# A graph layer on one core: VectorE's one-hots two score groups ahead, its column addition in four pieces, one source one-hot in eight moved from GpSimd to ScalarE

### Which function is being tuned?

```python
q = inputs @ Wq + bq
k = inputs @ Wk + bk
v = inputs @ Wv + bv
att = jax.nn.softmax(jnp.einsum('bmc,bnc->bmn', q, k), axis=-1)
att = att / (EPS_STAB + jnp.sum(att, axis=1, keepdims=True))
out = v * jnp.sum(att, axis=1)[..., None]
...
xw = x @ W
...
out = jax.ops.segment_sum(msg, d, num_segments=n_nodes)
```

### What does the change do?

Three things are altered. VectorE makes the code one-hots of group g+2 rather than g+1 ahead of group g's maximum. Its column addition of the tile before is cut into the four parts of the exponentials, and part 0 to 3 stands between the one-hots and the maximum of groups 4 to 7. In every fourth window (four of a tile's 16) ScalarE makes two source one-hots, with one more Square and a Relu twice as wide, and GpSimd makes one instead of two. The counting of degrees moves from after groups 3 and 6 to after groups 0 and 2.

```diff
         at += RING * CHUNKS * CODES // 2
         ctile = regionB[:, at:at + NP].bitcast(F16).rearrange("p (b t n) -> p b t n", b=2, t=T)
         at += NP
-        squares = regionB[:, at:at + P].bitcast(F16).rearrange("p (b n) -> p b n", b=2)
-        ON_ACT, ON_POOL, ON_DVE = (0,), (1, 2), (3,)
+        squares = regionB[:, at:at + 2 * P].bitcast(F16).rearrange("p (b s n) -> p b s n", b=2, s=2)
+        ON_DVE = (3,)
+        LEAD = 2
+
+        def on_act(u):
+            return (0, 1) if u % 4 == 0 else (0,)
+
+        def on_pool(u):
+            return (2,) if u % 4 == 0 else (1, 2)
 
         def column(table, t, u, q):
 
...
                 def source_squares(t, u):
                     n = t * WPT + (u + 1)
                     act.wait_ge(att_low, n)
-                    act.activation(squares[:, u % 2], col16[:, 0:P], ACT.Square, bias=column(low, t, u, ON_ACT[0]),
-                                   scale=-1.0).then_inc(att_square, 1)
+                    for q in on_act(u):
+                        ins = act.activation(squares[:, u % 2, q], col16[:, 0:P], ACT.Square, bias=column(low, t, u, q),
+                                             scale=-1.0)
+                    ins.then_inc(att_square, 1)
 
                 def source_onehots(t, u):
                     n = t * WPT + (u + 1)
                     act.wait_ge(att_square, n)
                     act.wait_ge(att_count, n)
-                    act.activation(lowhot[:, u % RING, ON_ACT[0]], squares[:, u % 2], ACT.Relu, bias=ones[:],
+                    n = len(on_act(u))
+                    act.activation(lowhot[:, u % RING, 0:n], squares[:, u % 2, 0:n], ACT.Relu, bias=ones[:],
                                    scale=-1.0).then_inc(att_low, 1)
 
                 def windows(t, b, between):
...
 
                     n = t * WPT + (u + 1)
                     wait_apart(pool, att_count, n, passed)
-                    for q in ON_POOL:
+                    for q in on_pool(u):
                         ins = pool.tensor_scalar(lowhot[:, u % RING, q], col16[:, 0:P], column(low, t, u, q),
                                                  None, ALU.is_equal)
                     ins.then_inc(att_pool, 1)
...
 
                     g, j = divmod(i, WIN)
                     at = slice(g * SUBS, (g + 1) * SUBS)
+                    if i > 0:
+                        dve.wait_ge(att_found, i)
                     dve.tensor_scalar(matches, distance[:, at].rearrange("p r e -> p (r e)"), float(j), None, ALU.is_equal,
                                       ALU.add, accum_out=found[:, g, j:j + 1]).then_inc(att_found, 1)
 
...
 
                     dve.wait_ge(att_acc, t + 1)
                     for g, (a, n) in enumerate(GROUPS):
-                        if g < NG - 1 or t < T - 1:
+                        if g < NG - LEAD or t < T - 1:
                             for v in range(WPG):
-                                code_onehots(t, (g + 1) * WPG + v)
+                                code_onehots(t, (g + LEAD) * WPG + v)
+                        if t > 0 and g >= NG - NQ:
+                            add_columns(t - 1, 1 - b, g - (NG - NQ))
                         dve.wait_ge(att_s, t * NG + (g + 1))
                         dve.tensor_scalar(score[:, b, a:a + n], ps[:, 2 + g % SB, 0:n], 1.0, None, ALU.mult, ALU.max,
                                           accum_out=mx[:, b, g:g + 1]).then_inc(att_sc, 1)
...
                     dve.tensor_tensor(soft[:, b, 2:3], rowbias[:, one], soft[:, b, 1:2], ALU.subtract
                                       ).then_inc(att_nb, 1)
 
-                def add_columns(t, b):
-                    dve.wait_ge(att_e, t * NQ + NQ)
-                    dve.tensor_reduce(soft[:, b, 3:4], rowsums[:, b], AX.X, ALU.add).then_inc(att_rz, 1)
-                    dve.wait_ge(att_rz, t * 3 + 1)
-                    dve.reciprocal(soft[:, b, 4:5], soft[:, b, 3:4]).then_inc(att_rz, 1)
-                    dve.wait_ge(att_rz, t * 3 + 2)
-                    dve.tensor_tensor(soft[:, b, 4:5], soft[:, b, 4:5], rowmask[:, t:t + 1], ALU.mult
-                                      ).then_inc(att_rz, 1)
-                    dve.wait_ge(att_rz, t * 3 + 3)
-                    dve.wait_ge(att_acc, t + 2)
-                    dve.scalar_tensor_tensor(out=acc, in0=score[:, b], scalar=soft[:, b, 4:5], in1=acc,
-                                             op0=ALU.mult, op1=ALU.add).then_inc(att_acc, 1)
+                def add_columns(t, b, part):
+                    if part == 0:
+                        dve.wait_ge(att_e, t * NQ + NQ)
+                        dve.tensor_reduce(soft[:, b, 3:4], rowsums[:, b], AX.X, ALU.add).then_inc(att_rz, 1)
+                        dve.wait_ge(att_rz, t * 3 + 1)
+                        dve.reciprocal(soft[:, b, 4:5], soft[:, b, 3:4]).then_inc(att_rz, 1)
+                        dve.wait_ge(att_rz, t * 3 + 2)
+                        dve.tensor_tensor(soft[:, b, 4:5], soft[:, b, 4:5], rowmask[:, t:t + 1], ALU.mult
+                                          ).then_inc(att_rz, 1)
+                        dve.wait_ge(att_rz, t * 3 + 3)
+                        dve.wait_ge(att_acc, t + 2)
+                    a, n = PARTS[part]
+                    ins = dve.scalar_tensor_tensor(out=acc[:, a:a + n], in0=score[:, b, a:a + n], scalar=soft[:, b, 4:5],
+                                                   in1=acc[:, a:a + n], op0=ALU.mult, op1=ALU.add)
+                    if part == NQ - 1:
+                        ins.then_inc(att_acc, 1)
 
                 dve.memset(acc, 0.0).then_inc(att_zero, 1)
                 dve.wait_ge(att_zero, 1)
                 dve.sem_inc(att_acc, 2)
                 g_split(0, 0)
                 g_split(1, 1)
-                for u in range(WPG):
+                for u in range(LEAD * WPG):
                     code_onehots(0, u)
                 row_maximum(0, 0, lambda g: None)
                 for t in range(1, T - 1):
...
                     def midway(g):
                         if g == 1:
                             g_split(t + 1, 1 - b)
-                        if g == NG // 2:
-                            add_columns(t - 1, 1 - b)
-                        if g in (3, 6) and (t - 1) * 2 < QW * WIN:
-                            count_degrees((t - 1) * 2 + (g == 6))
+                        if g in (0, 2) and (t - 1) * 2 < QW * WIN:
+                            count_degrees((t - 1) * 2 + (g == 2))
                     if t == T - 4:
                         dve.wait_ge(att_degout, 32)
                         dve.tensor_scalar(deg[:], deg[:], 1.0, None, ALU.add).then_inc(att_deg, 1)
...
                         dve.tensor_reduce(missed[:, 0:1], deg[:], AX.X, ALU.add).then_inc(recount_sum, 1)
                     row_maximum(t, b, midway)
                 link = chain(dve, dve_steps)
-                row_maximum(T - 1, 1, lambda g: add_columns(T - 2, 0) if g == NG // 2 else None)
+                row_maximum(T - 1, 1, lambda g: None)
                 dve.wait_ge(dinv_ready, 1)
                 row_factors(link)
                 dve.wait_ge(recount_all, 1)
                 link(dve.tensor_scalar(missed[0:1, 1:2], ps[0:1, 0, 0:1], float(E + NP), None, ALU.not_equal))
                 dve.tensor_copy(recount[0:1], missed[0:1, 1:2]).then_inc(recount_flag, 1)
-                add_columns(T - 1, 1)
+                for part in range(NQ):
+                    add_columns(T - 1, 1, part)
                 link(dve.memset(cs[:], 0.0))
                 last = N - (T - 1) * P
                 for bank in range(-(-T // K)):
```

### What did one profiled run look like?

The page is one execution under the profiler, slowest core; times in us unless marked ns, Lnnn a source line. Parts: engine busy times, 40 slices in busy tenths (PEclk is TensorE's granted clock), DMA queues, the critical chain, the costliest instruction groups (busy, mean ns, idle before and its releaser), DMA issues. The chain is left out here.

```text
span 2113.6 us, 37108 instructions
## 1 busy us (share of the span) xinstructions
PE 1921.0 (91%) x11577; PEld 990.5 (47%) x11582; DVE 1449.3 (69%) x4482; ACT 826.4 (39%) x2167; POOL 952.1 (45%) x1289
## 2 busy tenths in 40 slices
PE   7577899999999999999789999999999999999965
PEld 4333555555555555555444444444444444444422
DVE  8798699999999999989832432332333466666677
ACT  1322577777777777777712011111111000000037
POOL 2155788898888888889600000000000122222223
PEclk9699999999999999999999999999999999999989
DMA  7133011100111111111111111111211233333369
GB/s 245 45 125 119 30 39 39 39 37 22 39 38 39 39 39 39 39 39 39 38 38 40 62 70 56 68 62 56 74 56 56 96 114 114 114 120 127 116 195 122
DMA packets 57730, 152.33 MB, mean 72 GB/s; under 512 B 16543, under 2 KB 16543, under 8 KB 57599
## 3 DMA queue, kind: packets, MB, share of 16 engines
q1 hardware_dynamic: 39967, 117.83, 15.6%
q10 hardware_dynamic: 12672, 23.07, 3.5%
q0 software_dynamic: 4960, 9.83, 3.1%
HBM read 97.61 MB, written 53.10 MB: 71 GB/s over the span
## 5 line engine op out<-in xcount | busy, mean ns | idle before, releaser
L931 POOL TENSOR_SCALAR regionB<-col,regionB 128x128 f16<-128x128 f16 x960 | 712.9, 759 | 83.1 <-PE ps L820 79.8
L809 PE MATMUL ps<-regionA,regionZ 128*128 128x512 f16 (+1 forms) x2880 | 609.2, 361 | 0.4 <-DVE regionZ L977 0.2
L809 PEld LDWEIGHTS ps<-regionA,regionZ 128*128 128x128 f16 x2880 | 262.0, 98 | 252.3 <-DVE regionZ L977 0.4
L1359 PE MATMUL ps<-regionB,regionZ 128*128 128x512 f16 x1710 | 376.7, 381 | 0.0
L1359 PE MATMUL ps<-regionA,regionZ 128*128 128x512 f16 x1710 | 375.4, 380 | 0.0
L983 DVE TENSOR_SCALAR regionB<-col,regionB 128x120 f16<-128x120 f16 x1920 | 372.8, 271 | 0.3 <-issue 0.3
L1507 POOL TENSOR_TENSOR wide<-veps,half 128x1 f32<-128x1 f32 x30 | 16.5, 551 | 559.2 <-DVE veps L1451 559.2
L1359 PEld LDWEIGHTS ps<-regionA,regionZ 128*128 128x128 f16 x1710 | 167.5, 98 | 203.1 <-issue 2.2
L1359 PEld LDWEIGHTS ps<-regionB,regionZ 128*128 128x128 f16 x1710 | 167.9, 98 | 200.9 <-issue 4.0
L888 ACT CAST regionB<-ps 128x240 f16<-128x240 f32 x480 | 170.9, 356 | 214.5 <-PE ps L820 214.5
L1444 DVE SCALAR_TENSOR_TENSOR regionZ<-ps,f_z,rows 128x512 f32<-128x512 f32 x30 | 22.5, 751 | 281.1 <-PE ps L1360 281.1
(11 more groups left out here) (239 smaller groups left out, 2027.3 us busy)
## 6 DMA issues: line engine op xcount, KB each, us to landing
regionZ<-counts_dram SPq DMA_DIRECT2D x60, 960.0 KB, 4.7
counts_dram<-regionB SPq DMA_DIRECT2D x30, 928.0 KB, 3.7
regionZ<-in_x ACTq DMA_DIRECT2D x58, 256.0 KB, 2.6
mix_dram<-regionZ SPq DMA_DIRECT2D x30, 256.0 KB, 2.0
regionZ<-mix_dram ACTq DMA_DIRECT2D x30, 256.0 KB, 2.9
out<-regionB SPq DMA_DIRECT2D x30, 256.0 KB, 3.1
out<-regionZ POOLq DMA_DIRECT2D x30, 256.0 KB, 4.6
regionA<-in_W SPq DMA_DIRECT2D x3, 1024.0 KB, 18.7
```

The costliest lines, as they stand in the source:

```text
L809: ins = pe.matmul(ps[:, 2 + g % SB, 0:n], gparts[:, b, l, k, :], xparts[:, r, k, a:a + n], start=(k == 0 and l == 0 and r == 0), stop=(k = ...
L931: ins = pool.tensor_scalar(lowhot[:, u % RING, q], col16[:, 0:P], column(low, t, u, q), None, ALU.is_equal)
L1359: pe.matmul(ps[:, b, :], cbuf[:, b, i, :], y[:, i, h, :], start=False, stop=False)
```

### How fast was the old version?

| what | value |
|---|---|
| profiled execution, device time | 2115.47 us |
| its span in the profile | 2113.6 us |
| PE (TensorE matmul) busy, whole span | 1921.0 us (91%) |
| DVE (VectorE) busy | 1449.3 us (69%) |
| ACT (ScalarE) busy | 826.4 us (39%) |
| POOL (GpSimd) busy | 952.1 us (45%) |
| stretch 500 to 700 us: PE, DVE, ACT, POOL busy | 187.19, 184.57, 145.36, 177.27 us |
| granted TensorE clock in that stretch | 1.00 |
| first and last start of a score matmul (L809) | 226.3 and 1047.6 us |

### What was predicted before the run?

TensorE was taken to bound the stage, interrupted by VectorE. Per tile 1.9 us removed less 1.0 given back, over 28 tiles 25 us, plus 5: 2117.9 - 30 = 2088 us, 8 times in 10 between 2064 and 2111.

### Did it help?

Change in run time: -1.7%.

The changed kernel takes 2080.5 us (median of four runs, 2077.9 to 2084.5) against 2116.8 us before (median of four), a ratio of 0.983 with a 95% interval of 0.981 to 0.985: 36.3 us faster. The forecast was 2088 us, 30 us faster. The page of the profiled execution (2084.5 us), first the span and the busy times, then groups: count, busy us and mean ns of one, idle time before them and its releaser.

The account below looks back on a forecast made before the run.

Parts of the forecast that it names:

- The cause named: Counting matmuls of group 6: TensorE waits 0.73 us for VectorE's code one-hots behind the 4.12 us column addition, not for GpSimd.
- The amount removed: Idle before TensorE's counting matmuls: 1.9 us per tile, 53 us over about 28 full tiles, the most the change can remove.
- The amount given back: TensorE's new waits for maxima behind pieces, at groups 6 and 7: about 0.5 us each, 1.0 us per tile.
- the forecast 1.1 us: Length of one piece of VectorE's column addition, ahead of group 4's maximum: 1.1 us.
- The three small VectorE steps: Small steps on VectorE after the last exponential and before piece 0: 0.6 us together.
- easing of GpSimd, and lighter tiles once the degrees are counted: GpSimd's lighter load and tiles after degree counting: may add 5 us of gain; GpSimd's part itself buys little.
- its 0.5 us wait: TensorE's wait before group 6: group 4's maximum ends at 547.9, against group 6's start at 547.41.
- The sum: Whole kernel: 25 us from 0.9 us per tile over 28 tiles, plus 5, so 30 us off 2117.9, 2088 us.
- The other 5 us of the forecast: The gain that easing of GpSimd and lighter tiles after the degrees are counted may add: 5 us.
- The strongest way to the other side: Maxima behind pieces hold score banks in groups 4 to 7, 2.8 us per tile: +25 us, 2143 us; slower had 0.07.

### Why was the prediction right, and which terms of it were off?

**The cause named was right.** The prediction said that VectorE's whole column addition (4.12 us) made its code one-hots late, that TensorE waited for these before the counting matmuls, and that GpSimd, which the profile names, was not awaited. With the codes made two groups ahead alone, GpSimd's load unchanged, that wait fell from 53.6 to 1.3 us over the kernel. The trace of the kernel before says the same: group 6's two windows, VectorE's last one-hot of each (L986), and the counting matmuls:

```profile
550.35 0.28 DVE L986 TENSOR_SCALAR regionB<-col,regionB 128x128 f16<-128x128 f16 x1
...
550.89 0.37 PE L820 MATMUL ps<-regionB 128*128 128x120 f16 x4 [0.73 <-POOL regionB L931]
551.23 0.32 DVE L986 TENSOR_SCALAR regionB<-col,regionB 128x128 f16<-128x128 f16 x1
...
551.80 0.37 PE L820 MATMUL ps<-regionB 128*128 128x120 f16 x4 [0.54 <-ACT regionB L888]
```

Each window starts some 0.25 us after VectorE's last one-hot for it ends. Taken window by window over the whole stage, VectorE's one-hots are the last to be ready wherever TensorE stood, and GpSimd's were ready at least 9.4 us before.

The main cause of the 36.3 us is this: the lead of two groups and the pieces together take 50.7 us off (2117.0 to 2066.3 us), as TensorE no longer stands behind the one long addition; the move of a one-hot to ScalarE puts 14.3 us back (2066.3 to 2080.5 us).

**The amount removed was taken too small.** The prediction counted 53 us of idle time, and 53.6 us fell to 1.7 us. It left out that a window of counting matmuls which has to be awaited by itself parts the group into two runs of four at 0.37 us each, where a group that does not stall takes 0.58 us for all eight; their busy time fell from 149.3 to 140.2 us, 9.1 us more. With the lead alone TensorE's busy time fell by 15.6 us and its idle time by only 5.7 us.

**The amount given back was right in place and size.** Forecast were two waits per tile, before the scores of groups 6 and 7, of 0.5 us each, 28 us in all. The trace has 0.51 and 0.36 us in one tile, 24.3 us before these two groups in 28 tiles and 26.9 us before all score matmuls. With each piece put behind its group's maximum the wait fell to 8.2 us and the kernel took 2056.9 us, so the cause, pieces ahead of the maximum that frees the score bank, is shown. The piece is longer than the forecast 1.1 us: its row shows 1.28 us, and 1.20 us lie from its start to the maximum's. The three small VectorE steps ahead of it took 0.67 us (560.35 to 561.02) where 0.6 were forecast; the rows that the prediction pointed to for these two lengths show neither.

**One step failed: easing of GpSimd, and lighter tiles once the degrees are counted, "may add 5".** GpSimd's relief added nothing, and the way it was paid for cost 14.3 us. The prediction did see that ScalarE's extra Square and wider Relu push the last exponential back, and had it in its 0.5 us wait, but did not separate it: VectorE's wait for that exponential is 20.9 us in 21 tiles with the move and 5.3 us without, 0.7 us per tile, and set on the old kernel alone the move makes it 23.7 us slower. The tiles without degree counting added nothing either: in the changed kernel a tile takes 26.26 us with it (15 tiles from 252.70 to 646.53 us) and 26.24 us without (ten tiles from 672.78 to 935.22 us), in the kernel before 27.64 us (15 tiles from 250.29 us) and 27.63 us (nine tiles from 720.14 us). So where the degrees are counted is no part of the 36.3 us.

**The sum came close in part by luck.** TensorE's idle time fell by 24.9 us, and 25 were forecast. The other 5 us of the forecast had nothing behind them, and 10.5 us of shorter busy time, which the forecast did not have, came in their place.

**The strongest way to the other side**, in which the maxima behind pieces would hold up the scores by 0.7 us in each of groups 4 to 7 and make the kernel 25 us slower, did not come: only the scores of groups 6 and 7 waited in every tile, and over the kernel such waits came to 26.9 us, 0.9 us per tile and not 2.8.

### What carries over to other kernels?

Before work is moved off a busy engine, ask whether anyone waits for it, and what the receiving engine will now finish later: here GpSimd was busy 177.27 of 200 us, but five to eight windows ahead nearly throughout, so relieving it was worth nothing. Put the operation that frees a buffer for the bounding engine ahead of all work that nobody waits for; the same instructions in that order, each piece of the addition behind its group's maximum, were worth another 23.7 us. And when a wait is to go, count also the busy time that a stall in the middle of a group of matmuls costs.

### What did the runs show of the hardware that was not expected?

A long VectorE addition with two SBUF inputs can hold GpSimd for its whole length. GpSimd's one-hots, min, median and max ns, first in the kernel before (addition of 4125 ns), then after (pieces of up to 1315 ns):

```profile
L931 POOL TENSOR_SCALAR regionB<-col,regionB x960: 596/635/4431, 218.3 to 1038.6; 128x128 f16<-128x128 f16 x192
```

```profile
L941 POOL TENSOR_SCALAR regionB<-col,regionB x840: 596/621/1652, 219.6 to 1005.7; 128x128 f16<-128x128 f16 x168
```

The median is near 0.63 us in both, but the longest took 4431 ns before and 1652 ns after. The Trainium skill, "SBUF — State Buffer", section "SBUF: two separate sides", says that a VectorE operation with two SBUF inputs and a GpSimd operation that reads SBUF take a shared pair of ports as an exclusive lock, the second one standing until the first is done; these two maxima agree with it. It cost TensorE nothing here, since GpSimd was ahead: for every window that TensorE awaited in the kernel before, GpSimd's one-hots had been ready for at least 9.4 us.

Nor was it expected that moving one in eight of GpSimd's one-hots to ScalarE would cost the kernel before 23.7 us. The addition started 0.5 us later in each tile, TensorE's longest wait grew from 0.73 to 1.30 us, and in about one tile of three the granted clock then lay at 0.50 of full speed for 3.4 us, which it never did in this stage of the kernel before. Tiles with such a stretch took 28.9 to 29.2 us, the others 28.1 to 28.3 us, and those of the kernel before 27.6 us: by an estimate from these times two thirds of the loss would be there without the clock. That the longer wait brought on the lower clock is not shown.
